# A transformer layer in one core: statistics per tile, a second ScalarE root, branches behind the last output, all instruction orders redone

## The diff under test

Five things are edited. `bn_aggr` waits for the statistics of its own tile and is called tile by tile. Tiles 4 to 7 get their reciprocal root as tiles 0 to 3 do, by a ScalarE square root and 5 VectorE steps, where it was 12 VectorE steps; both roots stand ahead of the load of the exponential's table. Normalising tiles 2 and 3 goes from ScalarE to VectorE. The lower halves of the gate and up weights are made on VectorE, not on GpSimd. The branch of each engine waits for the last output sum. The orders of all engines are written anew, with chunk 1 brought forward, and two waits are added that the new order needs. Helpers for a split of the q, k and v products and for fused outputs are added with empty lists and make no instruction.

```diff
     fills = [
-        ("gram", 0), ("xnT", 0), ("bound", 0), ("kT", 0), ("qT", 0), ("vT", 0), ("wgT", 0), ("vo", 0), ("pT0", 0),
-        ("wuT", 0), ("pT0", 1), ("z", 0), ("wdT", 0), ("z", 1), ("pT0", 2), ("xqT", 0), ("z", 2), ("pT0", 3),
...
+        ("gram", 0), ("xnT", 0), ("bound", 0), ("kT", 0), ("qT", 0), ("vT", 0), ("xnT", 1), ("wgT", 0), ("vo", 0),
+        ("kT", 1), ("pT0", 0), ("vT", 1), ("z", 0), ("qT", 1), ("pT0", 1), ("vo", 1), ("xqT", 0), ("z", 1),
...
-    root_spans = [0]
+    root_spans = [0, 1]
-    act_norms = [2, 3, 4, 5, 6, 7, 8, 9, 10, 11, 12, 13, 14, 15]
-    dve_norms = [0, 1]
+    act_norms = [4, 5, 6, 7, 8, 9, 10, 11, 12, 13, 14, 15]
+    dve_norms = [0, 1, 2, 3]
...
         def redo_all(engine, program):
-
+            if pool_outs:
+                engine.wait_ge(out_done, len(pool_outs))
...
             engine.wait_ge(bound_steps, 5)
             safe = engine.value_load(scores_safe[0:1, 0:1])
...
                 if kind == "xnT":
-                    empty(("xnT", c), xn_T[:, c % 2, :])
+                    if c >= 2:
+                        act.wait_ge(bank_filled, max(place[(k, c - 2)] for k in ("qT", "kT", "vT")) + 1)
+                    empty(("xnT", c), xn_T[:, c % 2, :], high=xn_high[:, c % 2, :] if c in split_qkv else None)
...
                 if kind == "vT":
+                    if c >= 1:
+                        act.wait_ge(bank_filled, place[("vo", c - 1)] + 1)
                     empty(("vT", c), v_T[:, :], func=ACT.Relu, bias=bv_col[:, :])
...
# ScalarE, the head of its order
-            take_root(0); load_exp_table(); scale_bias(); empty_gram(); layer_norm(2); layer_norm(3)
-            magic(w_quant, 0); empty_qkv("xnT", 0); empty_bound(); magic(w_quant, 1); empty_qkv("kT", 0)
-            empty_qkv("qT", 0); high("kT", 0); empty_qkv("vT", 0); exp(0); empty_w(0); magic(w_quant, 2)
+            take_root(0); take_root(1); scale_bias(); load_exp_table(); empty_gram(); layer_norm(4); layer_norm(5)
+            empty_qkv("xnT", 0); magic(w_quant, 0); empty_bound(); layer_norm(6); layer_norm(7); empty_qkv("kT", 0)
+            empty_qkv("qT", 0); high("kT", 0); empty_qkv("vT", 0); empty_qkv("xnT", 1); empty_w(0); exp(0)
...
# VectorE
-            def mean_and_variance(n):
-
-                first, last = spans[n]
-                dve.wait_ge(stats_done, last)
-                for t in range(first, last):
-                    dve.bn_aggr(mean_var[:, t, :], stats[:, t, :]).then_inc(aggregated, 1)
+            def mean_and_variance(t):
+                dve.wait_ge(stats_done, t + 1)
+                dve.bn_aggr(mean_var[:, t, :], stats[:, t, :]).then_inc(aggregated, 1)
...
+            def low_weights(n, key):
+                dve.wait_ge(high_done, highs.index((key, 0)) + 1)
+                dve.tensor_tensor(w_low[:, n, :], w_T[:, n, :], w_high[:, n, :].bitcast(F32),
+                                  ALU.subtract).then_inc(w_low_done, 1)
...
-            tile_stats(0); tile_stats(1); tile_stats(2); tile_stats(3); mean_and_variance(0); tile_stats(4)
-            rstd_step(0, 0); weight_max(0); rstd_step(0, 1); block_scales(w_quant, 0); rstd_step(0, 2)
-            weight_max(1); rstd_step(0, 3); weight_max(2); rstd_step(0, 4); block_scales(w_quant, 1); rstd_finish(0)
-            block_scales(w_quant, 2); layer_norm(0); block_inverse(w_quant, 0); layer_norm(1)
...
+            tile_stats(0); tile_stats(1); tile_stats(2); mean_and_variance(0); mean_and_variance(1)
+            mean_and_variance(2); tile_stats(3); tile_stats(4); mean_and_variance(3); tile_stats(5)
+            mean_and_variance(4); rstd_step(0, 0); tile_stats(6); rstd_step(0, 1); tile_stats(7); rstd_step(0, 2)
+            mean_and_variance(5); mean_and_variance(6); mean_and_variance(7); rstd_step(0, 3); weight_max(0)
+            rstd_step(1, 0); rstd_step(0, 4); block_scales(w_quant, 0); rstd_step(1, 1); rstd_finish(0)
+            weight_max(1); rstd_step(1, 2); layer_norm(0); rstd_step(1, 3); layer_norm(1); rstd_step(1, 4)
+            block_scales(w_quant, 1); rstd_finish(1); layer_norm(2); layer_norm(3); block_inverse(w_quant, 0)
...
# TensorE, head and end of its order
-            fill_qkv("vT", 0); score(0); fill_weights("wgT", 0); fill_qkv("vo", 0); score(1); turn_p(0, 0)
-            fill_weights("wuT", 1); score(2); turn_p(1, 0); attend(0); fill_weights("wdT", 2); attend(1); score(3)
-            turn_p(2, 0); fill_xq(0); attend(2); turn_p(3, 0); gate_up(0); fill_qkv("xnT", 1); attend(3)
...
-            turn_p(14, 0); score(15); turn_h(14); turn_h(15); attend(14); down(14); turn_p(15, 0); down(15)
-            attend(15)
+            fill_qkv("vT", 0); fill_qkv("xnT", 1); score(0); fill_weights("wgT", 0); fill_qkv("vo", 0)
+            fill_qkv("kT", 1); turn_p(0, 0); score(1); fill_qkv("vT", 1); attend(0); fill_qkv("qT", 1); score(2)
+            turn_p(1, 0); fill_qkv("vo", 1); fill_xq(0); attend(1); score(3); turn_p(2, 0); fill_weights("wuT", 1)
+            attend(2); turn_p(3, 0); score(4); fill_xq(1); attend(3); fill_weights("wdT", 2); gate_up(0)
...
+            turn_h(13); attend(12); turn_p(14, 0); score(15); turn_p(13, 1); down(12); attend(13); attend(14)
+            turn_p(15, 0); down(13); turn_h(14); turn_h(15); attend(15); down(14); down(15)
```

More of the change, by code:

```diff
@@ L108, in layer_kernel @@
     magic_place = {key: n for n, key in enumerate(magics)}
[L112 removed]
+    highs = [("kT", 0), ("wgT", 0), ("kT", 1), ("qT", 1), ("wuT", 0), ("kT", 2), ("qT", 2), ("kT", 3), ("qT", 3)]
     lows = []
[L114 removed]
+    pool_lows = [("k", 0), ("k", 1), ("q", 1), ("k", 2), ("q", 2), ("k", 3), ("q", 3)]
     xq_lows = [c for c in range(chunks) if (c + 1) * PER_CHUNK > split_ffn_from]
[L118 removed]
+    pool_outs = [0, 1, 2, 3, 4, 5, 6, 7, 8, 11, 12, 10, 13, 9, 14, 15]
     dve_outs = []
[L120 removed]
+    fused_outs = []
+    split_qkv = []
+    attn_highs = []
+    attn_lows = []
+    out_order = [0, 1, 2, 3, 4, 5, 6, 7, 8, 11, 12, 10, 13, 9, 14, 15]
     spans = [(0, 4), (4, 8), (8, 16)]
@@ L211, in layer_kernel @@
         high_done = sem("high_done")
+        attn_high_done = sem("attn_high_done")
+        attn_low_done = sem("attn_low_done")
+        xn_low_done = sem("xn_low_done")
         xq_low_done = sem("xq_low_done")
@@ L246, in layer_kernel @@
         dve_out_done = sem("dve_out_done")
+        x_added = sem("x_added")
+        fused_out_done = sem("fused_out_done")
         ones_ready = sem("ones_ready")
@@ L332, in redo_all @@
         def redo_all(engine, program):
+            if pool_outs:
+                engine.wait_ge(out_done, len(pool_outs))
+            if dve_outs:
+                engine.wait_ge(dve_out_done, len(dve_outs))
+            if fused_outs:
+                engine.wait_ge(fused_out_done, len(fused_outs))
             engine.wait_ge(bound_steps, 5)
@@ L371, in _ @@
                     sp.wait_ge(out_done, pool_outs.index(t) + 1)
+                elif t in fused_outs:
+                    sp.wait_ge(fused_out_done, fused_outs.index(t) + 1)
                 else:
@@ L439, in add_out, with add_x @@
                 pool.tensor_tensor(z_sb[:, t, :], z_sb[:, t, :], x_ffn[:, t, :], ALU.add).then_inc(out_done, 1)
+            def add_x(t):
+                pool.wait_ge(bank_copied, copy_place[("z", order.index(t))] + 1)
+                pool.tensor_tensor(z_sb[:, t, :], z_sb[:, t, :], x_sb[:, t, :], ALU.add).then_inc(x_added, 1)
             def low_part(low, full, high, key, done):
@@ L457, in low_qk, with low_attn, low_xn @@
                                       ALU.subtract).then_inc(pool_qk_low_done, 1)
+            def low_attn(kind):
+                n, w = ("qT", "kT", "vT").index(kind), {"qT": wq_sb, "kT": wk_sb, "vT": wv_sb}[kind]
+                pool.wait_ge(attn_high_done, attn_highs.index(kind) + 1)
+                pool.tensor_tensor(attn_low[:, n, :], w[:, :], attn_high[:, n, :].bitcast(F32),
+                                   ALU.subtract).then_inc(attn_low_done, 1)
+            def low_xn(c):
+                pool.wait_ge(bank_copied, copy_place[("xnT", c)] + 1)
+                pool.tensor_tensor(xn_low[:, c % 2, :], xn_T[:, c % 2, :], xn_high[:, c % 2, :].bitcast(F32),
+                                   ALU.subtract).then_inc(xn_low_done, 1)
             def low_weights(n, key):
@@ new lines, in _ @@
+            dequantise(x_quant, 1); dequantise(w_quant, 2); low_xq(1); normalise(h_quant, 0); normalise(x_quant, 2)
+            dequantise(h_quant, 0); normalise(h_quant, 1); normalise(x_quant, 3); dequantise(x_quant, 2)
+            low_qk("k", 2); dequantise(h_quant, 1); normalise(h_quant, 2); low_qk("q", 2); dequantise(x_quant, 3)
+            low_qk("k", 3); normalise(h_quant, 3); low_qk("q", 3); dequantise(h_quant, 2); add_out(0)
+            dequantise(h_quant, 3); normalise(h_quant, 4); low_xq(2); normalise(h_quant, 5); add_out(1)
@@ new lines, in _ @@
```

(92 more changed lines are left out.)

115 lines of the change are left out of this document (19 added, 96 removed), and 19 rows, old and new, of the table fills.

## The program it belongs to

```python
def reference(x, Wq, bq, Wk, bk, Wv, bv, Wo, bo, w_gate, w_up, w_down):   # x is (2, 1024, 128) f32
    xn = layernorm(x)
    # attention, one head of width 128, causal, per batch of 1024 rows
    q, k, v = relu(xn @ Wq + bq), relu(xn @ Wk + bk), relu(xn @ Wv + bv)
    e = q @ k.T / sqrt(128) - 10000 * causal
    e = exp(e - max(e)); attn = e / sum(e)
    a = relu((attn @ v) @ Wo + bo)
    # FFN of width 352; operands quantised to FP4 with one scale per block of 16 along the contraction
    def fp4_linear(x, w): return quant(x) @ quant(w).T
    h = silu(fp4_linear(xn, w_gate)) * fp4_linear(xn, w_up)
    return x + a + fp4_linear(h, w_down)
```

## Where the time went without the edit

| | us |
|---|---|
| median of three runs | 110.64 |
| the profiled execution | 110.14 |
| its span | 108.3 |
| PE busy, with 42 matmuls that write nothing of use (6.2) | 97.0 |
| PEld busy | 84.2 |
| DVE busy | 87.6 |
| ACT busy | 79.4 |
| POOL busy | 62.2 |

### Profiler output for the unedited kernel

The page is one execution under the profiler, slowest core; times in us unless marked ns, Lnnn a source line. Parts: engine busy times, 40 slices in busy tenths (PEclk is TensorE's granted clock), DMA queues, the critical chain, the costliest instruction groups (busy, mean ns, idle before and its releaser), DMA issues.

```text
span 108.3 us, 2237 instructions
## 1 busy us (share of the span) xinstructions
PE 97.0 (90%) x682; PEld 84.2 (78%) x682; DVE 87.6 (81%) x291; ACT 79.4 (73%) x188; POOL 62.2 (57%) x94
## 2 busy tenths in 40 slices
PE   0994997966999999999999999999999999999930
PEld 0793464556684998688989998998999999999920
DVE  1399988897999799979899699969999499998310
ACT  0568798799999999889838749757755677866710
POOL 6007879823369998987945729851661507333340
PEclk9999999999999999999999999999999999999998
DMA  1991000000000000000000011000010000000120
GB/s 39 333 284 53 3 0 0 6 0 3 0 0 0 0 0 24 6 0 3 0 20 7 21 32 30 24 0 24 6 48 0 0 0 15 16 0 3 48 80 26
DMA packets 6493, 3.12 MB, mean 29 GB/s; under 512 B 912, under 2 KB 6480, under 8 KB 6480
## 3 DMA queue, kind: packets, MB, share of 16 engines
q1 hardware_dynamic: 5568, 2.43, 7.9%
q10 hardware_dynamic: 912, 0.54, 1.6%
HBM read 1.92 MB, written 1.05 MB: 27 GB/s over the span
## 4 chain that ended last, share of the span: by engine, by line
PE 86%; ACT 5%; POOL 3%; issue 1%; DVE 1%; POOLq 1%; ACTq 0%
PE shared L937 15%; PE shared L1040 14%; PE shared L1055 10%; PE shared L968 9%; PE gate L977 6%; PE shared L961 4%; PE scores L946 3%; PE scores L948 3%; PE scores L947 3%; PE scores L945 3%; PE gate L946 3%; PE up L946 2%; PE up L947 2%; PE gate L948 2%; PE up L948 2%; PE gate L947 2%
## 5 line engine op out<-in xcount | busy, mean ns | idle before, releaser
L433 POOL TENSOR_TENSOR h_q<-h_round,h_stat 128x352 f32<-128x352 f32 x15 | 12.0, 802 | 18.7 <-DVE h_round L739 18.6
L1040 PE MATMUL shared<-v_wo,p_T 128*128 128x128 f32 x144 | 18.6, 276 | 0.0
L1040 PEld LDWEIGHTS shared<-v_wo,p_T 128*128 128x128 f32 x144 | 17.4, 192 | 0.6 <-ACT p_T L505 0.4
L505 ACT ACTIVATE p_T<-shared 128x512 f32<-128x512 f32 (+3 forms) x24 | 11.7, 495 | 4.6 <-PE shared L937 4.6
L774 DVE TENSOR_REDUCE neg_max<-scores 128x1 f32<-128x128 f32 (+7 forms) x16 | 12.0, 747 | 1.9 <-PE scores L1010 1.7
L1055 PE MATMUL shared<-w_T,h_T 128*128 128x128 f32 (+1 forms) x96 | 13.1, 276 | 0.0
L425 POOL TENSOR_TENSOR h_norm<-h_sb,h_stat 128x352 f32<-128x352 f32 x15 | 11.8, 788 | 2.2 <-DVE h_stat L727 2.1
L581 ACT ACTIVATE p_sb<-scores,neg_max 128x128 f32<-128x128 f32 (+7 forms) x16 | 11.8, 740 | 1.0 <-DVE neg_max L774 0.8
L1055 PEld LDWEIGHTS shared<-w_T,h_T 128*128 128x128 f32 (+1 forms) x96 | 11.9, 191 | 0.1
L574 ACT ACTIVATE tanh_g<-gate 128x352 f32<-128x352 f32 x16 | 7.4, 465 | 6.1 <-PE up L948 6.0
L937 PE MATMUL shared<-ident,p_sb 128*128 128x128 f32 x72 | 11.4, 273 | 0.0
(11 more groups left out here) (134 smaller groups left out, 270.8 us busy)
## 6 DMA issues: line engine op xcount, KB each, us to landing
x_sb<-in_L_attn_x_dram SPq DMA_DIRECT2D x4, 256.0 KB, 3.6
out_dram<-z_sb SPq DMA_DIRECT2D x16, 64.0 KB, 1.5
w_raw<-in_L_ffn_w_down_dram ACTq DMA_DIRECT2D x1, 176.0 KB, 4.0
w_raw<-in_L_ffn_w_gate_dram ACTq DMA_DIRECT2D x1, 128.0 KB, 3.5
w_raw<-in_L_ffn_w_up_dram ACTq DMA_DIRECT2D x1, 128.0 KB, 4.0
wq_sb<-in_L_attn_Wq_dram SPq DMA_DIRECT2D x1, 64.0 KB, 3.6
wk_sb<-in_L_attn_Wk_dram SPq DMA_DIRECT2D x1, 64.0 KB, 3.8
wv_sb<-in_L_attn_Wv_dram SPq DMA_DIRECT2D x1, 64.0 KB, 3.9
```

What stands on the lines that cost most here:

```text
L433: pool.tensor_tensor(by_block(q.q[j]), by_block(q.rounded[j]), spread(q.stat[j][3], n), ALU.mult).then_inc(q.quantised_done, 1)
L505: act.activation(dst, shared[n % 3][:, src], func, **kw).then_inc(bank_copied, 1)
L1040: mm = pe.matmul(z_bank[:, :d], p_T[:, p % 2, k * P:(k + 1) * P], v_wo[:, order[p] // per_batch * per_batch + k, :], start=(k == 0), stop= ...
```

## Forecast, written ahead of the run

TensorE was taken to bound the kernel once under way, with ScalarE close to its limit between 14 and 26 us. The sum 110.64 + 0.8 - 1.2 - 0.3 gave about 110.0 us, range 108.0 to 112.0.

## On the chip

The edit saved 4.6% of the run time.

The kernel after took 105.18 us, median of four runs (105.17 to 105.87), against 110.55 us for the kernel before (109.86 to 110.65): a ratio of 0.9542, 95% interval 0.9487 to 0.9598. It is 5.4 us faster by the medians, 5.1 by the ratio. Medians and ratios in this document leave out the executions that took over 1.5% more than the fastest of the same kernel. The profiled execution took 105.17 us (before 110.14) with a span of 103.3 us (before 108.3).

The account below looks back on a forecast made before the run.

Parts of the forecast that it names:

- TensorE bounds the kernel, and the time can change only before 26 us and at the end: Whole kernel: TensorE busy from 26 us until the tail, same work after; time changes only before that and in last microseconds.
- ScalarE is close to its limit between 14 and 26 us, so only part of the idle time, 1.2 of 2.8 us, comes back: Between 14 and 26 us: ScalarE busy 10.8 of 12 us, so the new order fills 1.2 us of TensorE's idle time.
- The first transpose comes 0.8 us later: At the start: added VectorE statistics, aggregations, root steps and normalisations, less some work removed, delay the first transpose by 0.8 us.
- The end is 0.3 us shorter: At the end: useful products between the last probability transpose and its use win perhaps 0.3 us of idle time.
- The later branches run beside the last store and cost nothing: At the tail: moving the branches later costs nothing, as they run beside the last store; no term in the sum.
- The other side: ScalarE stays the limit and a new gap opens: Early stretch and later: no idle filled, 0.8 us start delay stays, a gap or two opens; 112.0 us, slower given 0.38.

Follow-up runs that it names:

- the new kernel with an opening of 6.55 us: The kernel after with one thing undone: engines no longer wait for the last output sum before they read the bound and branch; 106.20 us, ratio 0.9611.

## Review

### Why the prediction was wrong

The prediction was 110.0 us with a range of 108.0 to 112.0; the kernel took 105.18 us, 5.4 us less than before. The side was right and the size far off. The main cause of the outcome: TensorE, which does the same work before and after, no longer waits in the early stretch. Its idle time between 14 and 26 us fell from 2.79 to 0.13 us, and it ended 3.39 us earlier (100.38 against 103.77 us). The rest is the tail: from the last output sum to the end of the span it took 3.55 us before and 1.98 after. Two steps of the prediction failed in the main: that ScalarE's busy share allows only 1.2 us of the idle time to be filled, and that the place of the branches has no price. A third, that the first transpose comes 0.8 us later, failed as well.

- **TensorE bounds the kernel, and the time can change only before 26 us and at the end.** Right. TensorE was busy all the time from 26 us to the tail in both traces, and the 5.0 us of the span lie outside that stretch but for about 0.6 us of recorded busy time.
- **ScalarE is close to its limit between 14 and 26 us, so only part of the idle time, 1.2 of 2.8 us, comes back.** Wrong: 2.66 us came back, with ScalarE busy for 12.0 of 12 us and GpSimd for 11.5. The 2.8 us were no want of room on ScalarE. TensorE waited 1.6 us for the lower half of the quantised x, for which GpSimd had waited 2.0 us for a ScalarE copy, and in the same stretch ScalarE waited 1.1 us for TensorE. 1.16 us of room in 12 was enough. The prediction took the busy share of one engine for a bound on the whole chain, and gave nothing for the relief of the others. The runs price it: with 12 VectorE steps in place of the second ScalarE root the kernel took 106.62 us, with the lower halves of the weights on GpSimd 106.20, with tiles 2 and 3 on ScalarE 106.07; only the first of these is clear of the spread by itself. The new orders with all these parts and the late branches taken out took 109.12 us (110.76 for the kernel before beside it). So most of the gain needs the parts; the traces of the first two show idle time of TensorE again, 1.2 us for a copy and weights that come late and 0.57 us for a lower half, and in that of the third the first transpose starts 0.57 us later, at 10.36 us.
- **The first transpose comes 0.8 us later.** Wrong: 9.79 us against 9.76. VectorE's added statistics and root steps cost what the rows said, but a weight maximum (0.51 us), a block scale and three inverses (0.75 us) went out from ahead of the transpose, so that tiles 0 and 1 were normalised at 8.90 us in both traces, and tiles 2 and 3 at 9.73 us on VectorE where ScalarE had them at 9.71. The prediction also overlooked that ScalarE did these two only behind TensorE's opening of 36 matmuls without use. The trace of the kernel before has the shortest opening of all, 5.38 us. With 5.97 us, in the trace of the kernel before with the wait at its end, the first transpose came at 10.35; in the new kernel with an opening of 6.55 us it came at 9.87. So the move of the two tiles saves about half a microsecond in such an execution and nothing in the one that was read; how often such executions occur was not measured.
- **The end is 0.3 us shorter.** No idle time of TensorE stood in its last microseconds in either trace, so there was none to win; whatever the order gave there is part of the 0.59 us of recorded busy time and is not separated.
- **The later branches run beside the last store and cost nothing.** They cost nothing; the miss is that the early branches of the kernel before, with the register loads ahead of them, cost something. The wait alone, added to the kernel before, took it from 110.75 to 109.41 us, the end of the span from 3.55 to 1.95 us behind the last sum, and the issue of the last store from 1.88 to 0.34 us. The prediction stopped its reading at the last sum: 3.55 us from there to the end were to be seen in the trace, more than twice the 1.5 us that a store took to land.
- **The other side: ScalarE stays the limit and a new gap opens.** It did not come about here, but it is real for other orders: chunk 1 put back behind the first four tiles by hand gave 2.17 us of idle before 26 us and a new gap of 2.8 us behind it, for 112.81 us.

Added up in the two traces, where the span shrank by 5.0 us and the prediction's terms make 0.7: the idle time filled was 1.46 us more than its term, the start 0.94 better (0.14 us less idle time where 0.8 us of delay stood), the tail 1.57 better where nothing stood, and the end 0.3 worse, as its gain was not seen. That is 3.7 of the 4.3 us; the 0.59 us of recorded busy time are the rest and have no cause that is shown. The other 0.5 of the 4.8 us between 110.0 and 105.18 is the base: the sum started at 110.64 us, and the execution of the trace took 110.14.

Open is how much the place of chunk 1 is worth by itself. The two kernels made for it had stalls of their own (112.81 and 114.05 us), and only the idle time of 2.17 and 2.16 us in their early windows speaks for it. Nor was it shown why an early branch or register load lengthens the tail. The Trainium skill (CRC Debugging, Comparing the Two Runs) says that queue 14 carries the DMAs that refill the sequencers' instructions. The profile lists that queue, and queue 8, as instruction queues. In the three traces with early branches their last packets lie ahead of the last store's packets, and in the eight with late branches behind them. The Trainium skill (DMA: Bandwidth & Descriptors, Queues, rings and completion order) says that each DMA engine takes turns between its queues packet by packet. The order of the packets fits with refills that hold up a store in this way, but that they do is a guess: no run here changes them alone.

### What to carry to other kernels

Where the bounding engine has idle time in one stretch and no engine is full there, a new order can win nearly all of it together with small parts that relieve the engines beside it, even if the next engine shows 90% busy. Ask first who waits for whom: an engine that is 90% busy and waits for the bounding one is no limit yet. Then count the room that each engine has, and look for parts that take work off whichever engine becomes full (here three small ones were worth 0.7 to 1.6 us each, two of them within the spread, and together with the late branches 3.6 of 5.1 us by the ratios). Look too at what the first product of the chain stands behind: work whose length changes from one execution to the next should not be ahead of it in any engine's order. Compare the time from the last computed output to the end of the span with what a store takes to land; if it is more than that, look at what the sequencers do meanwhile, and let branches and register loads wait for the last output. When an interleaved order of four engines is changed by hand to isolate one thing, read the windows of its trace before its time is believed.

### What the runs showed of the hardware

The issue of one store of 64 KB took 0.34 us in the median and 1.88 us when the last engine branched at its start (0.95 us in another kernel with early branches). In the kernel with the new orders, the old parts and early branches the longest issue was 0.40 us and yet the end of the span came 2.93 us after the last sum (104.77 to 107.7): there the wait for the landing was 2.2 us, not 1.2 as in the kernel after. So the delay shows up in the issue or in the landing.

A load of ScalarE's function table took 1.28 us in both traces. Both square roots of the kernel after stand between the first load and the second, so the second root needs none of its own. The Trainium skill (ScalarE: Activation LUTs, What ACT_TABLE_LOAD costs) has about 1283 ns for the load itself; the trace agrees.

The granted clock of TensorE stayed at 1.00 through 2.8 us of idle time in 7 us in the kernel with chunk 1 put back. In the kernel with the old orders and the new head of VectorE's order TensorE was busy for 4.6 of the 8 us between 26 and 34 us, and the clock then stood at 0.50, the lower level of 1.2 GHz, from 34 to 36 us:

```profile
26.00:30.00 4.00, 2.46 (x18) 1.00 0.00 2
30.00:34.00 4.00, 2.14 (x6) 0.85 0.00 0
34.00:36.00 2.00, 2.00 (x7) 0.50 0.00 0
36.00:38.00 2.00, 2.00 (x13) 0.94 0.00 0
```

This execution took 114.41 us and had a mean granted clock of 0.985, as had one of 114.00 us; two of 112.60 and 112.66 us had 1.000. So the fall of the clock goes with about 1.4 us.

TensorE's opening, 36 matmuls that write nothing of use, took between 5.38 and 6.88 us in eleven traces, with no wait among them. In the kernel before TensorE's rows have 7 matmuls in each of the microseconds from 3 to 5 us, 10 in the next and 11 in each of the two after; in the trace with 6.88 us there are 6 or 7 up to 8 us and 10 in the next. The granted clock of these rows is 1.00 all the time, and what sets the moment of the change was not shown.
